# Expert attention of a two-block network: scores made once, their probabilities turned by TensorE, in head pairs

## The chip, the core and the metric

One core of one Trainium2 chip runs the whole program in one launch. The metric is the device time of that launch in microseconds. Times below are of the profiled execution or of the three timed runs, and always say which.

## What is computed

Four batches (B = 4) of 512 tokens with 128 channels pass through two blocks. The first block is a softmax attention with 16 heads (called l0 in the code), then an expert attention (ffn). The second block is a gated linear attention (gla), then a mixture of eight experts (moe). Each stage is followed by a residual sum and a layer norm. The change touches ffn alone. For one batch it is, cut to what matters (8 heads of 64, 8 experts, causal):

```python
q = (x @ w_q).reshape(b, n, HEADS, DIM_HEAD).transpose(0, 2, 1, 3)
k = (x @ w_k).reshape(b, n, HEADS, DIM_HEAD).transpose(0, 2, 1, 3)
gates = jax.nn.sigmoid((x @ w_gate).reshape(b, n, HEADS, EXPERTS).transpose(0, 2, 1, 3))
gm = jax.nn.one_hot(jnp.argmax(gates, axis=-1), EXPERTS, dtype=x.dtype) * gates
values = jnp.einsum('bhne,ehdk,bnd->bhnk', gm, value_experts, x)
sim = jnp.einsum('bhid,bhjd->bhij', q * SCALE, k)
attn = jax.nn.softmax(jnp.where(causal_mask, jnp.finfo(sim.dtype).min, sim), axis=-1)
out = jnp.einsum('bhij,bhjk->bhik', attn, values)
out = jnp.einsum('bhne,ehkd,bhnk->bhnd', gm, output_experts, out).sum(axis=1)
```

## The kernel before

Everything of a batch stays in SBUF. Every engine has its own hand-written program, and all of them follow one order. Each stage is a Python generator that is cut into units (a `yield` ends one). `unit_order` (called by `side_by_side` and that by `two_by_two`) deals the units of two stages of different batches onto the same engines, in proportion to the estimated times in `UNIT_TIMES`; A_FIRST lets the first stage run a little ahead. The program of one pair of batches is: l0 of the second batch beside ffn of the first, gla beside ffn of the second, gla beside moe, l0 of the next pair beside moe. Ahead of the first pair l0 runs alone, behind the last moe runs alone. So ffn runs four times: twice beside l0 (in the profile at 126.8 and 848 us) and twice beside gla (at 366.6 and 1087 us). "The other stage" below means that l0 or gla. Within an engine nothing overtakes: an instruction that waits on a semaphore holds up everything behind it, the other stage's included.

The other stage l0 has, for each of 64 tiles, a score matmul S (bank<-region, 72 rows) whose row maxima DVE reduces (m_tok, L1217), and a second, transposed score matmul ST (bank<-region, 75 rows) whose exponentials ACT writes (probs_a, L934). Once both run beside ffn each has one PSUM bank, so S waits for the reduction of the S before it and ST for the exponential of the ST before it. Every fourth ST is followed by four value matmuls (probs_a,vaug) in four 16-wide column strips.

ffn of one batch, `HALF` = 4 heads at a time, matmuls of PE through the helper `mm` (L535), PE transposes through `turn_tiles` (L540):
- Projections (12 matmuls, `project`): ACT rounds to fp32r, DVE makes the rest (L1286, L1289).
- Maxima: for each of 16 tiles of a half (4 heads, 4 query tiles), scores in [query, key] form (two fp32r matmuls, bank<-f_k,f_q), then DVE adds the causal cut and takes the row maximum (L1307, the result tile is scratch). The maxima are split into three bf16 parts and turned (fmT).
- Values: 32 matmuls of 512 columns against the value experts (bank<-experts,x_chan); for each token tile ACT copies the first (L992) and DVE overwrites it by predicate seven times (L1330), each waiting for the one before; POOL multiplies by the gate (L501).
- Loop over u = 0..24 for a half, two units to a step: scores once more in [key, query] form, two fp32r matmuls (bank<-f_q,f_k) and one bf16 matmul that subtracts the maximum (bank<-fmT,pick_h); ACT takes the exponential (L1003); POOL cuts the diagonal block (L513); PE multiplies with `vals`, 64 value columns and 64 columns of ones (bank<-probs_b,vals), so that rows 64 to 127 of the bank hold the sum. ACT makes the reciprocal by Ln and Exp (L1012, L1014), DVE multiplies (L1343), ACT copies to the upper rows (L1020). From u = 8 on, one chunk to a step: PE spreads the gates over the rows (`mask_rows`, bank<-gmT,pick_wide), DVE multiplies them with the head's output (L1353, g_in), PE multiplies with the output experts (bank<-tiles_b,experts, semaphore oe), 32 chunks a batch.
- The second half's projections run inside the first half's loop. Then comes the tail: copy, transposes, residual, layer norm.

## Time and profile before

| | us |
|---|---|
| timed runs, median (lowest to highest, 3 runs) | 1468.12 (1466.38 to 1469.07) |
| the profiled execution's own time | 1467.68 |
| its span in the trace | 1466.0 |
| PE busy in the span | 1196.9 (82%) |
| DVE busy | 834.7 (57%) |
| ACT busy | 507.5 (35%) |
| POOL busy | 68.1 (5%) |

Ends of matmuls are modelled and overlap the next start, so PE's busy share is more than the share in which it streams. The idle time of an engine is named by what ended it. A view of windows gives, for each stretch, its length and the busy time of PE, of PE's weight loads, DVE, ACT and POOL.

### The profile page before, as it was taken

Reading aid. Unit: us, or ns where it says so; the run is one execution under the profiler, and the core shown is the slowest. Engines: PE = TensorE matmul, PEld = TensorE weight load, DVE = VectorE, ACT = ScalarE, POOL = GpSimd, SP = SyncE. Lnnn points to the kernel's source line nnn. Section 1 sums busy time; section 2 is a strip of 40 time slices with the busy share of each in tenths; the row PEclk is TensorE's granted clock in tenths of the full one; section 3 lists DMA queues with packets and bytes.
Section 4 is the critical chain, followed back from the end, with each engine's and each line's share of the span. In section 5 each row is a group of like instructions: output and inputs, shape, how many; then the busy total and the mean of one; then the engine's idle time right before and its main releaser. Section 6 shows DMA issues by size and latency. Waiting matters only on the chain.

```text
span 1466.0 us, 17029 instructions
## 1 busy us (share of the span) xinstructions
PE 1196.9 (82%) x4392; PEld 583.5 (40%) x4392; DVE 834.7 (57%) x1833; ACT 507.5 (35%) x909; POOL 68.1 (5%) x161
## 2 busy tenths in 40 slices
PE   3875899887779898995888568988977798989797
PEld 1112443343426564552322233433434355536443
DVE  3645676724675855865653276665266766567522
ACT  1363125453403133333354421453632131342243
POOL 1000010000011010000000000100000100000000
PEclk7698899999799999998999879998998999999999
DMA  4501200000010001002200240000000100010000
GB/s 119 182 26 33 76 2 2 2 1 1 0 44 14 2 1 58 1 1 80 51 2 1 99 136 12 2 2 2 1 1 1 58 1 1 1 58 1 2 8 8
DMA packets 18830, 40.08 MB, mean 27 GB/s; under 512 B 3436, under 2 KB 15468, under 8 KB 17116
## 3 DMA queue, kind: packets, MB, share of 16 engines
q1 hardware_dynamic: 18728, 38.88, 8.5%
q8 instruction: 45, 0.74, 0.2%
q14 instruction: 57, 0.47, 0.1%
HBM read 31.29 MB, written 7.59 MB: 27 GB/s over the span
## 4 chain that ended last, share of the span: by engine, by line
issue 42%; PE 41%; DVE 9%; ACT 3%; SPq 1%; DMA 1%; POOL 1%; DVEq 0%; ACTq 0%; POOLq 0%
PE bank L535 40%; DVE m_tok L1217 2%; DVE tiles_b L1353 1%; POOL vals L501 1%; PE bank L540 1%; ACT probs_a L934 1%; SPq L342 1%; DVE ln_st_a L1159 1%; DMA experts<-w_in 1%; ACT probs_b L1003 1%; DMA k_scr<-probs_a 0%; DVE x_tok L1169 0%; DVE ln_st_b L1159 0%; ACT tiles_a L938 0%; DVE f_q L1286 0%
## 5 line engine op out<-in xcount | busy, mean ns | idle before, releaser
L535 PE MATMUL bank<-region 128*128 128x128 f32 (+3 forms) x1120 | 268.0, 347 | 80.2 <-ACT probs_a L934 28.7
L1217 DVE TENSOR_REDUCE m_tok<-bank 128x1 f32<-128x512 f32 x256 | 169.0, 686 | 121.6 <-PE bank L535 120.2
L535 PEld LDWEIGHTS bank<-region 128*128 128x128 f32 (+2 forms) x1120 | 129.3, 154 | 248.0 <-ACT probs_a L934 84.0
L934 ACT ACTIVATE probs_a<-bank 128x512 f32<-128x512 f32 x256 | 149.9, 596 | 186.0 <-PE bank L535 185.3
L535 PE MATMUL bank<-tiles_b,experts 128*128 128x512 f32 x256 | 139.7, 628 | 21.8 <-DVE tiles_b L1353 21.2
L535 PE MATMUL bank<-probs_b,experts 128*128 128x512 f32 x256 | 137.2, 618 | 13.5 <-DMA region<-k_scr 10.7
L1353 DVE TENSOR_TENSOR tiles_b<-bank,tiles_b 128x512 f32<-128x512 f32 x128 | 87.5, 686 | 103.3 <-PE bank L535 102.0
L1090 ACT ACTIVATE probs_b<-bank,b1c 128x512 f32<-128x512 f32 x128 | 87.9, 687 | 167.4 <-PE bank L535 167.4
L535 PE MATMUL bank<-x_chan,experts 128*128 128x512 f32 x256 | 137.1, 619 | 0.0
L535 PE MATMUL bank<-experts,x_chan 128*128 128x512 f32 x256 | 125.7, 642 | 6.9 <-DVE vals L1330 6.9
L1003 ACT ACTIVATE probs_b<-bank 128x512 f32<-128x512 f32 (+3 forms) x128 | 55.8, 436 | 164.3 <-PE bank L535 163.8
L1330 DVE COPY_PREDICATED vals<-oh,bank 128x512 f32<-128x512 uint32 x112 | 81.3, 726 | 40.1 <-PE bank L535 22.1
L535 PE MATMUL bank<-f_q,f_k 128*128 128x512 f32 (+3 forms) x256 | 89.0, 431 | 14.9 <-POOL vals L501 8.0
L535 PE MATMUL bank<-probs_b,vals 128*128 128x512 f32 (+3 forms) x256 | 97.5, 463 | 0.1
L535 PE MATMUL bank<-gmT,pick_wide 96*128 96x512 f32 x128 | 89.3, 698 | 0.0
L535 PE MATMUL bank<-f_k,f_q 128*128 128x128 f32 (+3 forms) x256 | 66.7, 394 | 19.2 <-DVE fm_tok L1307 10.9
L535 PEld LDWEIGHTS bank<-experts,x_chan 128*128 128x128 f32 x256 | 47.1, 201 | 81.3 <-DVE vals L1330 54.2
L1307 DVE CUSTOM_DVE_ANT_0 tiles_b<-bank,cut_row 128x128 f32<-128x128 f32 (+3 forms) x128 | 59.4, 489 | 30.1 <-PE bank L535 24.3
L535 PEld LDWEIGHTS bank<-probs_b,experts 128*128 128x128 f32 x256 | 46.7, 196 | 74.4 <-issue 48.1
L535 PE MATMUL bank<-probs_a,vaug 128*16 128x512 f32 x512 | 71.6, 633 | 2.4 <-ACT probs_a L934 2.4
L1523 DVE TENSOR_TENSOR tiles_b<-bank,tiles_b 128x512 f32<-128x512 f32 x32 | 22.0, 689 | 86.6 <-PE bank L535 81.7
L535 PEld LDWEIGHTS bank<-f_q,f_k 128*128 128x128 f32 x256 | 46.8, 205 | 50.8 <-issue 23.4
(210 smaller groups left out, 1327.7 us busy)
## 6 DMA issues: line engine op xcount, KB each, us to landing
experts<-w_in SPq DMA_DIRECT2D x4, 2048.0 KB, 7.7
k_scr<-probs_a SPq DMA_DIRECT2D x12, 384.0 KB, 4.1
experts<-ve_in SPq DMA_DIRECT2D x2, 2048.0 KB, 8.3
experts<-oe_in SPq DMA_DIRECT2D x2, 2048.0 KB, 13.4
region<-q_scr SPq DMA_DIRECT2D x4, 864.0 KB
region<-k_scr SPq DMA_DIRECT2D x4, 864.0 KB
q_scr<-probs_a SPq DMA_DIRECT2D x4, 384.0 KB, 3.4
region<-q_scr SPq DMA_DIRECT2D x4, 288.0 KB
```

The costliest lines, as they stand in the source:

```text
L342: sp.dma_start(t[:], src).then_inc(loaded, 16)
L501: pool.tensor_tensor(v, v, gsm[:, 0, heads].unsqueeze(2).to_broadcast([P, HF, FD]), ALU.mult).then_inc(s["vals_in"], 1)
L535: return pe.matmul(o, lhsT=l, rhs=r, start=start, stop=stop, skip_group_check=True)
L540: last = pe.transpose(dst[:, t * P:(t + 1) * P], src(t), w["ident"][:])
L934: act.activation(probs_a[:, j % RING_A, :], bank[st_bank(first, j)[0]][:], ACT.Exp).then_inc(s["st_exp"], 1)
L1003: act.activation(probs_b[:, j % RING, 0:n], bank[B5][:, 0:n], ACT.Exp).then_inc(s["fst_exp"], 1)
L1090: act.activation(probs_b[:, i % RING, :], bank[B3 + i % 2][:], ACT.Relu, bias=w["b1c"][:, i:i + 1]).then_inc(s["relu"], 1)
L1217: dve.tensor_reduce(m_tok[:, n:n + 1], bank[s_bank(batch, first, u, n)[0]][:], AX.X, ALU.max).then_inc(s["s_max"], 1)
L1307: dve.tensor_tensor_reduce(tiles_b[:, i % 2, 0:n], bank[B3 + u % 3][:, 0:n], w["cut_row"][:, S - n:S], 1.0, -3.4e38, ALU.add, ALU.max, fm_ ...
L1330: dve.copy_predicated(v, oh[:, heads, e].bitcast(U32).unsqueeze(2).to_broadcast([P, HF, FD]), bank[B3 + i % 3][:].rearrange("p (h k) -> p ...
L1353: dve.tensor_tensor(tiles_b[:, c % 2, :], bank[mask_bank(half, u)][:], tiles_b[:, 3 + h % 2, :], ALU.mult).then_inc(s["g_in"], 1)
L1523: dve.tensor_tensor(to, bank[B5][:], tiles_b[:, e % 2, :], ALU.mult).then_inc(s["moe_mul"], 1)
```

## The change

ffn is rewritten as one pass over head pairs (`DUO` = 2) of `STEPS` = 44 steps of two units each, after the projections and the values, which now come before any score:
- Scores are made once, in [query, key] form. DVE adds the cut and takes the negated maximum, and the sum itself is written to a ring of four tiles (`p_ring`). ACT takes the exponential in place with the maximum as bias and accumulates the row sum (f_den). PE turns the tile by one to four 128x128 transposes into bank B5, ACT copies it back (probs_b).
- The three-matmul scores in [key, query] form, the maxima's split and turn, POOL's cut and the ones in `vals` are gone. Values of two heads go into two 64-wide column strips of one bank (B6), 128 query columns at a time.
- The reciprocal of the sums is multiplied into the gates on DVE (`gate_parts`, four small instructions for each pair of heads). Ln, Exp, the multiplication and the copy to the upper rows go; one ACT copy for each pair (`heads_done`) comes. The gates are turned four times a batch instead of once.
- A chunk is one expert of a head pair; there are still 32. Banks: scores B3, gates' rows B4, turned probabilities and the later projections B5, values B6, output B7, one each, where scores had three.
- `UNIT_TIMES["ffn"]` gets 137 units in place of 189, with smaller estimates, so the other stage's units fall more densely between ffn's.

```diff
+TURN_LAG, VALUE_LAG, GATE_AT, FO_AT, MASK_LAG, OUT_LAG = 2, 4, 8, 10, 11, 12
+STEPS = CHUNKS + OUT_LAG
+LATE_PROJ = {9: 0, 11: 1, 13: 2, 17: 3, 19: 4, 21: 5}
...
+def step_times(u):
+
+    turns, scores, chunk = TURN_LAG <= u < HF * T + TURN_LAG, u < HF * T, MASK_LAG <= u < CHUNKS + MASK_LAG
+    a = 0.86 * (u >= OUT_LAG) + 0.35 * scores + 0.35 * turns
+    b = 0.35 * (VALUE_LAG <= u < HF * T + VALUE_LAG) + 0.3 * chunk + 0.86 * (u in LATE_PROJ)
+    return [max(a, 0.6), max(b, 0.7 * chunk, 0.3)]
...
-    ffn=[1] + [1.09] * (len(PROJ) + 1) + MAX_UNITS + [0.77] * (T * EF) + [1.57] * 2 + [1.84] * (2 * (TILES_H + OUT_LAG + 1))
-    + MAX_UNITS + [1.84] * (2 * (TILES_H + OUT_LAG + 1)) + [1, 1] + [1] * LN_UNITS,
+    ffn=[1] + [1.09] * (len(PROJ) + 1) + [0.86] * (T * EF) + [0.5] * 2 + [t for u in range(STEPS) for t in step_times(u)]
+    + [1, 1] + [1] * LN_UNITS,
...
-        vals = sb("vals", [P, T, HF, P])
+        vals = sb("vals", [P, T, HF, FD])
+        p_ring = sb("p_ring", [P, P_RING, S])
...
+        def tile_of(g):
+
+            duo, i = divmod(g, TILES_D)
+            t, which = divmod(i, DUO)
+            return duo, t, which, DUO * duo + which
...
-            pool.memset(vals[:, :, :, FD:P], 1.0).then_inc(const_ready, 1)
...
-                            pool.affine_select(out=probs_b[:, j % RING, 0:P], in_=probs_b[:, j % RING, 0:P],
-                                               compare_op=ALU.is_ge, fill=0.0, base=0, pattern=[[1, P]],
-                                               channel_multiplier=-1).then_inc(s["fst_cut"], 1)
...
-                            o = bank[B5][:, 0:n]
-                            mm(o, f_k[:, hh, 0, kt * P:(kt + 1) * P], f_q[:, hh, kt * P:S], True, False)
-                            mm(o, f_k[:, hh, 1, kt * P:(kt + 1) * P], f_q[:, hh, kt * P:S], False, False)
-                            mm(o, pick_h[:, hh:hh + 1].to_broadcast([PAD, P]), fmT[:, kt * P:S], False, True).then_inc(s["fst"], 1)
...
-                            mm(bank[B4 + 2 * (h % 2)][:, kt * P:S], vals[:, kt, h, :], probs_b[:, j % RING, 0:S - kt * P],
-                               kt == 0, kt == T - 1).then_inc(s["fpv"], 1)
...
+                def output(c):
+
+                    if c == 0 and batch[1] == 1:
+                        pe.wait_ge(s["ffn_done"], counter((batch[0], 0))("ffn_done", 1))
+                    pe.wait_ge(s["g_in"], at("g_in", c + 1))
+                    mm(bank[B7][:], w["oe"][:, c, :], tiles_b[:, c % 2, :], c == 0, c == CHUNKS - 1).then_inc(s["oe"], 1)
+
+                def scores(g):
+
+                    duo, t, which, h = tile_of(g)
+                    n, slot = (t + 1) * P, h % HALF
+                    if g == 0:
+                        pe.wait_ge(s["ve_sel"], at("ve_sel", T * (EF - 1)))
+                    else:
+                        pe.wait_ge(s["fs_max"], at("fs_max", g))
+                    if g % TILES_D == 0:
+                        pe.wait_ge(s["fp_lo"], at("fp_lo", 2 * DUO * (duo + 1)))
+                    mm(bank[B3][:, 0:n], f_q[:, slot, t * P:n], f_k[:, slot, 0, 0:n], True, False)
+                    mm(bank[B3][:, 0:n], f_q[:, slot, t * P:n], f_k[:, slot, 1, 0:n], False, True).then_inc(s["fs"], 1)
+
+                def turn_probs(g, u):
+
+                    t = tile_of(g)[1]
+                    pe.wait_ge(s["f_exp"], at("f_exp", g + 1))
+                    if g:
+                        pe.wait_ge(s["f_back"], at("f_back", g))
+                    if u - 1 in LATE_PROJ:
+                        pe.wait_ge(s["fp_lo"], at("fp_lo", 2 * HALF + TAKEN[LATE_PROJ[u - 1]]))
+                    for kt in range(t + 1):
+                        last = pe.transpose(bank[B5][:, kt * P:(kt + 1) * P], p_ring[:, g % P_RING, kt * P:(kt + 1) * P], w["ident"][:])
+                    last.then_inc(s["f_turn"], 1)
+
+                def values(m):
+
+                    duo, t = divmod(m, T)
+                    pe.wait_ge(s["f_back"], at("f_back", DUO * (m + 1)))
+                    if m == 0:
                         pe.wait_ge(s["vals_in"], at("vals_in", T))
...
+                    if t == 0 and duo:
+                        pe.wait_ge(s["fo_in"], at("fo_in", duo))
+                    for kt in range(t + 1):
+                        for which in range(DUO):
+                            last = mm(bank[B6][FD * which:FD * (which + 1), t * P:(t + 1) * P], vals[:, kt, DUO * duo + which, :],
+                                      probs_b[:, (DUO * m + which) % RING, kt * P:(kt + 1) * P], kt == 0, kt == t)
+                            if kt == t:
+                                last.then_inc(s["fpv"], 1)
+
+                def mask(c):
+
+                    duo, e = divmod(c, EF)
+                    if e == 0:
+                        pe.wait_ge(s["gm_sb"], at("gm_sb", duo + 1))
+                    else:
+                        pe.wait_ge(s["g_in"], at("g_in", c))
+                    mm(bank[B4][:], pick_wide[:, e].rearrange("p h k -> p (h k)"), gmT[:]).then_inc(s["mask"], 1)
+
+                for u in range(STEPS):
+                    if gates_due(u) is not None:
+                        gate_rows(gates_due(u))
+                    if u >= OUT_LAG:
+                        output(u - OUT_LAG)
+                    if u < HF * T:
+                        scores(u)
+                    if TURN_LAG <= u < HF * T + TURN_LAG:
+                        turn_probs(u - TURN_LAG, u)
+                    yield
+                    if VALUE_LAG <= u <= HF * T + 2 and u % 2 == 0:
+                        values((u - VALUE_LAG) // DUO)
+                    if MASK_LAG <= u < CHUNKS + MASK_LAG:
+                        mask(u - MASK_LAG)
+                    if u in LATE_PROJ:
+                        project(1, LATE_PROJ[u])
...
-                            act.activation(tiles_b[0:FD, 2, :], bank[B4 + 2 * (h % 2)][FD:P, :], ACT.Ln).then_inc(s["f_ln"], 1)
-                            act.wait_ge(s["f_ln"], at("f_ln", h + 1))
-                            act.activation(tiles_b[0:FD, 2, :], tiles_b[0:FD, 2, :], ACT.Exp, scale=-1.0).then_inc(s["f_rec"], 1)
...
+                def bring_back(g):
+
+                    n = (tile_of(g)[1] + 1) * P
+                    act.wait_ge(s["f_turn"], at("f_turn", g + 1))
+                    if g >= RING:
+                        act.wait_ge(s["fpv"], at("fpv", DUO * ((g - RING) // DUO + 1)))
+                    act.activation(probs_b[:, g % RING, 0:n], bank[B5][:, 0:n], ACT.Copy).then_inc(s["f_back"], 1)
+
+                def exponential(g):
+
+                    duo, t, which, h = tile_of(g)
+                    p = p_ring[:, g % P_RING, 0:(t + 1) * P]
+                    act.wait_ge(s["fs_max"], at("fs_max", g + 1))
+                    act.activation(p, p, ACT.Exp, scale=-1.0, bias=f_negmax[:, t, h:h + 1], accum_out=f_den[:, t, h:h + 1]).then_inc(s["f_exp"], 1)
...
+                    dve.tensor_tensor_reduce(p_ring[:, g % P_RING, 0:n], bank[B3][:, 0:n], w["cut_row"][:, S - n:S], -1.0, 3.4e38,
+                                             ALU.add, ALU.min, f_negmax[:, t, h:h + 1]).then_inc(s["fs_max"], 1)
...
+                    link(dve.reciprocal(f_rec[:], f_den[:, :, DUO * duo:DUO * (duo + 1)]))
+                    link(dve.tensor_tensor(gm_norm[:], gm_raw[:, :, DUO * duo:DUO * (duo + 1), :],
+                                           f_rec[:].unsqueeze(3).to_broadcast([P, T, DUO, EF]), ALU.mult))
+                    link(dve.tensor_copy(hi, gm_norm[:]))
+                    dve.tensor_tensor(lo, gm_norm[:], hi.bitcast(F32), ALU.subtract).then_inc(s["g_cut"], 1)
...
+                def weigh(c):
+
+                    duo, e = divmod(c, EF)
+                    if e == 0:
+                        dve.wait_ge(s["fo_in"], at("fo_in", duo + 1))
+                    dve.wait_ge(s["mask"], at("mask", c + 1))
+                    if c >= 2:
+                        dve.wait_ge(s["oe"], at("oe", c - 1))
+                    dve.tensor_tensor(tiles_b[:, c % 2, :], bank[B4][:], tiles_b[:, 3 + duo % 2, :], ALU.mult).then_inc(s["g_in"], 1)
```

What this moves is seen on two engines. First PE, in the first ffn beside l0, in the loop where scores and chunks run together. Before (`region` is l0's scores, `probs_a,vaug` its values; `gmT,pick_wide` spreads the gates of a chunk, `tiles_b,experts` is the output matmul that waits, by g_in, for DVE's product of a chunk):

```order
L535 MATMUL bank<-gmT,pick_wide 128x512 [waits g_in]
L754 ISA
L757 ISA [waits fo_lo]
L535 MATMUL bank<-probs_b,vals 128x512 [waits fst_cut]
L597 ISA
L535 MATMUL bank<-region 128x512 [waits st_exp]
L728 ISA
L535 MATMUL bank<-f_q,f_k 128x256 [waits fst_exp]
L535 MATMUL bank<-f_q,f_k 128x256
L535 MATMUL bank<-fmT,pick_h 128x256
L741 ISA
L535 MATMUL bank<-tiles_b,experts 128x512 [waits g_in]
```

Now:

```order
L600 ISA
L538 MATMUL bank<-region 128x512 [waits st_exp]
L743 ISA
L538 MATMUL bank<-gmT,pick_wide 128x512 [waits g_in]
L600 ISA
L538 MATMUL bank<-region 128x512 [waits st_exp]
L608 ISA
L610 ISA [waits st_exp]
L538 MATMUL bank<-probs_a,vaug 16x512 [waits o_sb]
L538 MATMUL bank<-probs_a,vaug 16x512 x3
L694 ISA
L538 MATMUL bank<-tiles_b,experts 128x512 [waits g_in]
```

In both the output matmul takes DVE's product with the gates that were spread last. Before, ffn's values and its second scores stood between the two, besides a unit of the other stage; now only a unit of the other stage does. The new scores and the transposes stand behind the output matmul.

Then ACT, same stage and same part of the loop. Before (L934 is l0's exponential, L1003 ffn's, L1012 and L1014 the reciprocal):

```order
L1003 ACTIVATE probs_b<-bank 128x384 [waits fpv]
L931 ISA
L933 ISA [waits st_out]
L934 ACTIVATE probs_a<-bank 128x512 [waits pv]
L1009 ISA
L1011 ISA [waits fpv]
L1012 ACTIVATE tiles_b<-bank 64x512 [waits fo_lo]
L1013 ISA
L1014 ACTIVATE tiles_b<-tiles_b 64x512 [waits f_ln]
L931 ISA
L933 ISA [waits st_out]
L934 ACTIVATE probs_a<-bank 128x512 [waits pv]
```

Now (L936 is l0's exponential, L999 the copy back of turned probabilities, L1006 ffn's exponential):

```order
L999 ACTIVATE probs_b<-bank 128x256 [waits fpv]
L1005 ISA
L1006 ACTIVATE p_ring,f_den<-p_ring,f_negmax 128x384 [waits fs_max]
L933 ISA
L935 ISA [waits st_out]
L936 ACTIVATE probs_a<-bank 128x512 [waits pv]
L933 ISA
L935 ISA [waits st_out]
L936 ACTIVATE probs_a<-bank 128x512 [waits pv]
L933 ISA
L935 ISA [waits st_out]
L936 ACTIVATE probs_a<-bank 128x512 [waits pv]
```

Ahead of each group of l0's exponentials ACT now has two instructions of ffn, a copy that waits for PE's transposes and an exponential that waits for DVE's maximum, and the group is of three where it was one or two.

## Rows read from the trace of the kernel before

**Rows 1.** The page: span, PE, and ffn's row maxima as a group.
```profile
span 1466.0 us, 17029 instructions
PE 1196.9 (82%) x4392; PEld 583.5 (40%) x4392; DVE 834.7 (57%) x1833; ACT 507.5 (35%) x909; POOL 68.1 (5%) x161
...
L1307 DVE CUSTOM_DVE_ANT_0 tiles_b<-bank,cut_row 128x128 f32<-128x128 f32 (+3 forms) x128 | 59.4, 489 | 30.1 <-PE bank L535 24.3
```
**Rows 2.** Windows, ffn beside l0: length, then PE, PEld, DVE, ACT, POOL busy, PEclk.
```profile
126.80:148.90 22.10, 12.68 (x35) 5.89 (x33) 17.65 (x33) 9.15 (x17) 0.00 (x0) 0.73 0.28 83
148.90:162.00 13.10, 9.52 (x39) 7.44 (x40) 8.14 (x36) 0.59 (x1) 0.00 (x0) 0.76 0.65 164
162.00:197.00 35.00, 31.67 (x73) 12.88 (x71) 22.85 (x32) 3.57 (x6) 4.17 (x4) 0.94 0.01 2
197.00:271.00 74.00, 68.45 (x261) 30.70 (x264) 49.91 (x86) 34.41 (x62) 4.68 (x16) 0.95 0.01 2
271.00:289.50 18.50, 14.70 (x82) 7.55 (x74) 13.78 (x48) 5.92 (x10) 0.00 (x0) 1.00 0.01 3
289.50:362.00 72.50, 63.89 (x254) 29.45 (x253) 23.78 (x48) 34.83 (x65) 4.68 (x16) 0.91 0.00 1
...
sum 239.80, PE 201.95 PEld 94.37 DVE 138.35 ACT 89.06 POOL 13.52; mean PE 28.85 PEld 13.48 DVE 19.76 ACT 12.72 POOL 1.93
```
**Rows 3.** Windows, ffn beside gla, same columns.
```profile
366.60:380.50 13.90, 11.40 (x30) 4.63 (x30) 11.20 (x22) 7.79 (x17) 0.00 (x0) 0.88 0.00 1
380.50:398.50 18.00, 11.84 (x55) 9.46 (x56) 12.25 (x42) 5.32 (x10) 0.00 (x0) 0.72 0.00 0
398.50:437.00 38.50, 32.29 (x67) 11.34 (x65) 28.10 (x39) 3.57 (x6) 3.37 (x4) 0.94 0.05 11
437.00:499.50 62.50, 56.66 (x237) 34.74 (x237) 40.02 (x72) 19.15 (x36) 6.61 (x17) 0.92 0.07 28
499.50:516.00 16.50, 13.54 (x69) 11.33 (x68) 13.27 (x49) 0.32 (x1) 0.00 (x0) 0.79 0.01 1
516.00:564.50 48.50, 43.29 (x180) 25.93 (x180) 26.00 (x60) 16.08 (x34) 5.45 (x16) 1.00 0.00 1
...
sum 202.90, PE 170.60 PEld 98.62 DVE 133.09 ACT 53.81 POOL 15.44; mean PE 24.37 PEld 14.09 DVE 19.01 ACT 7.69 POOL 2.21
```
**Rows 4.** Timeline, second half's loop beside l0: start, length, instruction, idle before.
```profile
326.67 0.59 PE L535 MATMUL bank<-gmT,pick_wide 96*128 96x512 f32 x1
...
327.39 0.69 DVE L1353 TENSOR_TENSOR tiles_b<-bank,tiles_b 128x512 f32<-128x512 f32 x1 [3.03 <-PE bank L535]
...
328.42 0.60 ACT L934 ACTIVATE probs_a<-bank 128x512 f32<-128x512 f32 x1
...
329.07 0.39 PE L535 MATMUL bank<-region 75*128 75x512 bf16 x1 [0.89 <-ACT probs_a L934]
...
329.98 1.02 PE L535 MATMUL bank<-tiles_b,experts 128*128 128x512 f32 x2
...
330.84 0.38 PE L535 MATMUL bank<-region 75*128 75x512 bf16 x1
...
331.15 1.05 PE L535 MATMUL bank<-probs_a,vaug 128*16 128x512 f32 x8
...
332.13 0.50 PE L535 MATMUL bank<-gmT,pick_wide 96*128 96x512 f32 x1
```
**Rows 5.** Timeline of PE: four transposes of l0.
```profile
254.18 0.60 PE L540 MATMUL bank<-ident,tiles_a 128*128 128x128 f32 x4
```
**Rows 6.** Timeline, values beside l0: predicated copies of DVE.
```profile
186.36 0.73 DVE L1330 COPY_PREDICATED vals<-oh,bank 128x512 f32<-128x512 uint32 x1 [0.24 <-DVE vals L1330]
...
187.51 0.73 DVE L1330 COPY_PREDICATED vals<-oh,bank 128x512 f32<-128x512 uint32 x1 [0.42 <-PE bank L535]
...
188.37 0.69 DVE L1217 TENSOR_REDUCE m_tok<-bank 128x1 f32<-128x512 f32 x1
...
188.98 0.71 DVE L1330 COPY_PREDICATED vals<-oh,bank 128x512 f32<-128x512 uint32 x1
```

More of the change, by code:

```diff
@@ L493, in ffn @@
                 class_b_free(pool, "ffn", batch)
[L494 removed]
+                yield from waits(2 + len(PROJ))
                 for i in range(T * EF):
@@ L1022, in ffn, with gate_rows @@
-                act.wait_ge(s["oe"], at("oe", HF * PAIRS))
+                for i in range(T * EF):
+                    if i % EF == 0:
+                        t = i // EF
+                        act.wait_ge(s["ve"], at("ve", i + 1))
+                        act.activation(vals[:, t], bank[B3 + i % 3][:].rearrange("p (h k) -> p h k", h=HF),
+                                       ACT.Copy).then_inc(s["ve_first"], 1)
+                    yield
+                yield from waits(2)
+                def gate_rows(duo):
+                    act.wait_ge(s["gm_t"], at("gm_t", duo + 1))
+                    act.activation(gmT[:], bank[B4][:], ACT.Copy).then_inc(s["gm_sb"], 1)
@@ new lines, in heads_done @@
+                def heads_done(duo):
+                    act.wait_ge(s["fpv"], at("fpv", TILES_D * (duo + 1)))
+                    if duo >= 2:
+                        act.wait_ge(s["g_in"], at("g_in", EF * (duo - 1)))
+                    else:
+                        act.wait_ge(s["g_cut"], at("g_cut", 1))
+                    act.activation(tiles_b[:, 3 + duo % 2, :], bank[B6][:], ACT.Copy).then_inc(s["fo_in"], 1)
+                for u in range(STEPS):
+                    if gates_due(u) is not None:
+                        gate_rows(gates_due(u))
+                    if TURN_LAG <= u < HF * T + TURN_LAG:
+                        bring_back(u - TURN_LAG)
+                    if u < HF * T:
+                        exponential(u)
+                    yield
+                    if u % TILES_D == FO_AT % TILES_D and u >= FO_AT and (u - FO_AT) // TILES_D < DUOS:
+                        heads_done((u - FO_AT) // TILES_D)
+                    if u in LATE_PROJ:
+                        round_proj(1, LATE_PROJ[u])
+                    yield
```

338 lines of the change are left out of this document (97 added, 241 removed).

## The prediction

> **What bounds the kernel now.** I read the page first [rows 1]: PE is busy in 82% of the span, far ahead of the others. That share holds the modelled ends of matmuls, so I asked how much of a stretch PE really streams. A 512-column pass of an f32 matmul takes 0.43 us: two of them start at 329.98 and the next matmul starts at 330.84 [rows 4], though the row says 1.02. Each record so overlaps the next by about 0.16 us. Passes of 512 columns in bf16 or fp32r take half of that, 0.21 to 0.23 us, and a 128-column f32 transpose 0.11 us ((0.60 - 0.16) / 4) [rows 5].
>
> Then the windows of the two kinds of stage that hold ffn [rows 2, 3]. Beside l0 a stage lasts 239.8 us, beside gla 202.9 us, and each occurs twice, 885 of the 1466 us. With the prices above ffn's own matmuls take 117 us of a stage: projections and gates 11, first scores 9.5, values against the experts 27.5 (32 x 0.86), second scores 14, probabilities times values 17, gates' rows 7.5, output 27.5, transposes 2. l0 adds some 46 us and gla some 24. So PE streams in about 163 of 240 us and 141 of 203 us; the rest is waits in order and time at the lower clock. No engine is full: DVE is busy in 138 and 133 us. **What bounds the stage is how the waits of two in-order programs interlock**, and the worst places are the two stretches of row maxima (148.9 to 162.0 and 271.0 to 289.5; 380.5 to 398.5 and 499.5 to 516.0), 31.6 us beside l0 and 34.5 us beside gla, for 9.5 us of ffn's matmuls; PEclk falls to 0.72 in one of them. A pattern to keep in mind is at 329.07 [rows 4]: two units of l0 stand next to each other, and the second transposed score waits for ACT's exponential of the first, 1.28 us after the first started at 327.79.
>
> **The change, part by part.** PE's work for one batch:
> - Second scores go: three passes for each of 32 tiles, of 320 columns on average, 0.145 us each: -13.9 us.
> - Values: 32 products of 320 columns, two passes, 0.54 us each, 17.2 us. Now 40 pairs of 128-column products, one pair in two column strips. l0's four strips take 1.05 us for eight passes [rows 4], where one after another they would take 3.4, so strips overlap and a pair costs 0.22 us, 8.8 in all: -8.4 us. Serial strips, the other bound, would give back 8.8 us.
> - Transposes: 80 of probabilities and 12 more of gates at 0.11: +10.1 us. The maxima's own small turns go: -0.5 us.
> Together -12.7 us for a batch. DVE loses L1343 and the splits (about 7 us) and gains 16 small instructions (about 4 us). ACT loses Ln, Exp and a copy (15 us) and gains a copy back for each tile (14 us) and eight larger copies (5 us); the exponential gets a bias and a sum, which no row prices together: between 0 and 0.25 us each, I take 0.12. POOL's cut goes from the path; it is busy 5% and gives nothing else [rows 1].
>
> What counts is the order. I lay a step of the middle part (u = 12 to 31, scores and chunks together) along the rows' durations, from the end of DVE's product at 0. Between engines 0.19 us pass after a matmul, 0.05 after the others. Output matmul 0.05 to 0.91; scores to 1.21 (two passes of 320 columns); transposes to 1.48. Beside l0 three of its units fall in most steps, two behind the transposes and one behind the gates' rows. First unit: S and ST, to 1.92. DVE takes the maximum of ffn's tile at 1.40 (0.49 [rows 1]), then l0's reduction to 2.54. ACT copies back from 1.67 to 2.11, takes ffn's exponential to 2.7 and only then l0's to 3.25. So the second unit's ST starts at 3.3, ends at 3.5; values (0.28 on average) and gates' rows to 4.03; the third unit; DVE's product at 4.2 to 4.9. PE streams 3.5 of these 4.9 us; the product is waited for 0.4 us of it, since only one unit of l0 lies between gates' rows and output, and ACT's queue costs the rest. With every fifth unit's four strips 5.15, with two units only 3.6; at 2.8 units a step 4.85. 20 steps are 97 us, with late projections and four gate turns 100. The 12 steps ahead have no chunks: maximum 0.57 and reduction 0.61 on DVE bound the first eight (1.2 to 1.3 each), two units of l0 and two projections the other four: 25 us. The 12 behind have chunks alone: output 0.86, gates' rows 0.23, product 0.69 and the passes between them, 2.05, and with some l0 units 27 us in all.
> Values phase: a predicated copy each 0.97 us (0.73 and a 0.24 wait for its own semaphore), 1.47 with a reduction between two of them (187.51 to 188.98) [rows 6]. Now some 15 reductions fall there, five before: 35 us become 40. POOL's last multiplication, once waited for, is covered by the first steps.
>
> Beside l0: 22 (projections) + 40 + 25 + 100 + 27 + 5 (tail) and 4 for the lower clock, as its share now = 223, against 239.8: **-17 us**.
> Beside gla only 1.45 units come to a step and gla has little for PE (0.65 us a step) and for ACT, but 0.84 us a unit for DVE. The ring is output 0.86, scores 0.30, transposes 0.27, values 0.28, gates' rows 0.23, product 0.69 and three passes between engines, 2.9; DVE's gla unit ahead of the product adds 0.4, gla's bursts of matmuls 0.3: 3.6 a step, 72 us, 75 with projections. Before it 24, behind it 28 (2.3 each). 14 + 41 + 24 + 75 + 28 + 5 and 2 for the clock = 189, against 202.9: **-14 us**.
> All else stands. 2 x (17 + 14) = 62 us; the profiled execution's 1467.7 us, which is within 0.5 us of the median, becomes **1406 us**.
>
> **A rule against the strips.** Behind l0's strips the gates' rows start 0.07 us before their modelled end, where 0.16 is usual [rows 4]: a change of strip width costs at most 0.1 us, 1.6 us for 16 groups in a batch. The Trainium skill (TensorEngine Tiling (Array Packing), Tiling Modes) says that a change of the tiling mode drains the engine; by that rule and this price the time would be 1412, and the trace agrees that something of that size is there.
>
> **The rivals.**
> 1. *The ring hides itself*: the waits that I add do not come on top, because l0's units slip into them as they do now, and a step costs halfway between PE's stream and mine: 4.2 and 3.1 us in 20 steps: another -13 and -10 a stage, doubled -46: 1360. For it: PE's losses in the loops now are only some 15 of 74 us [rows 2]. Against: those loops have other matmuls between gates' rows and output.
> 2. *Strips run one after another* at 128 columns, where l0's have 512 to hide loads in: 6.5 of the 8.8 us lie on the path, four times: 1432.
> 3. *The clock* (ends slower). In the stretches of maxima, where PE stood still between short scores, PEclk was 0.72 to 0.79 beside gla and 0.76 in the first beside l0; in the loops, where large matmuls follow each other, it was 0.91 to 1.00 [rows 2, 3]. The new middle part has short matmuls with a wait in every step, and the first 12 steps have hardly anything else. A step at 1.2 GHz lasts as long as its doubled stream, 7.0 and 5.2 us, so 2.1 and 1.6 us more than at 2.4 GHz. The gain of 31 us a pair is gone when 8 to 9 of the 32 steps from u = 12 on run so in each stage; with 16 of 32 the time is 1406 + 2 x 16 x 3.7 = 1524. Against: the loop from 289.5 to 362.0 waits in nearly every step too and still had 0.91 [rows 2], and the four transposes at 254.18 ran at the full rate [rows 5].
> 4. *Even*: l0's units next to each other cost what the maxima's stretches gave; steps of 5.6 and 4.2 us: 1460 to 1471.
>
> **Chances.** Forecast 0.54; the ring hides itself 0.13; serial strips 0.16; even 0.05; clock 0.12. All but the clock and most of "even" are faster. A measurement of this kernel can tell some 0.2% (3 us) from no change: faster 0.83, same 0.04, slower 0.13. The range goes from 1364 to 1466: it takes in both bounds of the strips, of ACT's exponential (0.25 us in 64 heavy steps of a pair, at most 26 us) and most of rival 1, and leaves out the clock.
>
> **What would show it.** Right: no stretch of maxima; predicated copies at 1.47 us beside l0; mask to mask 4.9 us beside l0 and 3.6 beside gla in the middle part; two-strip products in which two records start within 0.02 us; idle time of PE ended by DVE's product (L1347) near 10 us a stage; stages of 223 and 189 us. Wrong: PEclk under 0.85 in the middle part (rival 3), products at 0.44 us a pair (rival 2), steps under 4.3 us beside l0 (rival 1), or a wait that I do not name, such as bank B5's turn, copy, projection, rest, turn.

## The result, and the profile after

The changed kernel takes 1549.01 us (median of 4 runs, 1542.58 to 1550.12), the kernel before 1468.59 us on the same chip. The ratio is 1.054 (95% interval 1.051 to 1.057): **5.4% slower**, 80 us. The prediction was 1406 us, faster. The profiled execution has a span of 1547.0 us, against 1466.0 [rows 1]. One execution of run 2 below (1634.1 us) and one of the kernel before (1493.12 us), both at a lower granted clock than the rest, are left out of the medians and ratios.

The stages that hold ffn, as windows. The columns are those of [rows 2]; behind PEclk stand the share in which the DMA engines were busy and GB/s. First beside l0, cut at projections, values, the 11 steps ahead of the first gates' rows, the middle part (gates' rows start, scores still run), the steps behind the last scores, and the tail:

```profile
126.30:148.10 21.80, 12.49 (x34) 6.12 (x33) 16.01 (x30) 8.00 (x14) 0.00 (x0) 0.73 0.30 85
148.10:185.60 37.50, 33.58 (x83) 13.08 (x82) 31.15 (x47) 2.98 (x5) 3.27 (x4) 0.99 0.22 58
185.60:216.40 30.80, 25.80 (x123) 14.66 (x123) 17.95 (x47) 15.74 (x42) 0.89 (x1) 0.72 0.01 2
216.40:345.00 128.60, 97.15 (x452) 44.27 (x452) 55.75 (x126) 57.04 (x124) 0.00 (x0) 0.93 0.01 1
345.00:384.20 39.20, 29.39 (x132) 13.34 (x130) 13.49 (x33) 9.62 (x19) 0.00 (x0) 0.94 0.00 1
...
sum 262.50, PE 199.59 PEld 91.91 DVE 136.60 ACT 93.97 POOL 4.17; mean PE 33.26 PEld 15.32 DVE 22.77 ACT 15.66 POOL 0.69
```

The same cuts beside gla:

```profile
388.80:403.00 14.20, 13.38 (x38) 6.72 (x39) 9.93 (x19) 7.20 (x15) 0.00 (x0) 0.81 0.01 2
403.00:451.40 48.40, 35.85 (x91) 12.63 (x90) 38.07 (x52) 7.38 (x14) 4.70 (x4) 1.00 0.00 0
451.40:477.80 26.40, 19.39 (x125) 14.89 (x125) 14.70 (x45) 12.71 (x36) 1.22 (x1) 0.87 0.22 81
477.80:568.30 90.50, 69.49 (x373) 44.82 (x374) 51.98 (x134) 27.21 (x72) 0.00 (x0) 0.96 0.00 1
568.30:600.00 31.70, 21.79 (x97) 10.87 (x95) 13.44 (x32) 4.57 (x10) 0.00 (x0) 1.00 0.00 1
...
sum 216.80, PE 162.07 PEld 91.33 DVE 130.37 ACT 60.65 POOL 5.92; mean PE 27.01 PEld 15.22 DVE 21.73 ACT 10.11 POOL 0.99
```

The first is 22.7 us longer than before, the second 13.9 us [rows 2, 3]. The second pair of batches takes 265.3 and 218.6 us where the kernel before took 239.0 and 202.0. Together that is 79.5 of the 81 us; the other stages stand. The middle part, 20 steps, takes 6.4 us a step beside l0 and 4.5 beside gla. PE is busy for less time than before; it waits longer. Which waits, the groups of PE say (busy, mean ns, then idle time ahead by what ended it). After:

```profile
L538 PE MATMUL bank<-region 128*128 128x128 f32 (+3 forms) x1120 | 274.1, 350 | 119.6 <-ACT probs_a L936 52.7 <-DVE m_tok L1223 32.7 <-DMA region<-k_scr 18.7
L538 PE MATMUL bank<-tiles_b,experts 128*128 128x512 f32 x256 | 157.4, 700 | 73.9 <-DVE tiles_b L1347 73.8
L538 PE MATMUL bank<-experts,x_chan 128*128 128x512 f32 x256 | 127.4, 614 | 20.9 <-DVE vals L1309 20.9
```

And before:

```profile
L535 PE MATMUL bank<-region 128*128 128x128 f32 (+3 forms) x1120 | 268.0, 347 | 80.2 <-ACT probs_a L934 28.7 <-DMA region<-k_scr 18.6 <-DVE m_tok L1217 14.2
L535 PE MATMUL bank<-tiles_b,experts 128*128 128x512 f32 x256 | 139.7, 628 | 21.8 <-DVE tiles_b L1353 21.2
```

The output's wait for DVE's product grew by 52 us, l0's waits for its own exponential and reduction by 42 us. Most of the first stands beside gla: of the 73.9 us a stage there has 17.2 in the middle part and 9.0 behind it, a stage beside l0 3.2 and 7.5. (With PE's turn of the gates, which waits for the same product, the middle parts have 19.0 and 4.8 us.) Where it comes from shows the timeline of one step beside gla:

```profile
516.28 1.02 PE L538 MATMUL bank<-tiles_b,experts 128*128 128x512 f32 x2
516.74 0.91 PE L538 MATMUL bank<-f_k,f_q 128*128 128x384 f32 x2
517.49 0.38 PE L719 MATMUL bank<-ident,p_ring 128*128 128x128 f32 x2
...
517.94 0.56 DVE L1324 CUSTOM_DVE_ANT_0 p_ring<-bank,cut_row 128x384 f32<-128x384 f32 x1 [1.20 <-PE bank L719]
...
518.17 0.50 PE L538 MATMUL bank<-gmT,pick_wide 128*128 128x512 f32 x1
...
518.42 0.88 DVE L1446 TENSOR_TENSOR region<-region 128x256 f32<-128x256 f32 x2
...
519.53 0.69 DVE L1347 TENSOR_TENSOR tiles_b<-bank,tiles_b 128x512 f32<-128x512 f32 x1 [0.23 <-DVE region L1446]
520.28 1.77 PE L538 MATMUL bank<-tiles_b,experts 128*128 128x512 f32 x2 [1.60 <-DVE tiles_b L1347]
```

Read it as a ring: output (516.28), the scores behind it (to 517.49), DVE's maximum of these scores (517.94), then gla's two operations, and only then the product (519.53), for which the next output waits (520.28). That is 4.0 us. The line of the maximum names the turns (L719) as what ended its wait. By the kernel's code the maximum waits for turns issued two steps earlier and for the scores of its own step, so what it waited for here are the scores, whose modelled end is 517.65. The gates' rows were there at 518.67; they are not what the product waits for. It stands in DVE's queue behind work that itself waits for scores which PE issues *after the output*.

Beside l0 the other wait is as plain, two units of l0 next to each other and ACT with four jobs in between:

```profile
305.10 0.38 PE L538 MATMUL bank<-region 75*128 75x512 bf16 x1
...
305.38 0.60 ACT L999 ACTIVATE probs_b<-bank 128x512 f32<-128x512 f32 x1 [1.81 <-PE bank L719]
305.88 0.39 ACT L1006 ACTIVATE p_ring<-p_ring,f_negmax 128x128 f32<-128x128 f32 x1
306.17 0.19 ACT L1006 ACTIVATION_READ_ACCUMULATOR p_ring<-p_ring,f_negmax 128x1 f32 x1
306.26 0.59 ACT L936 ACTIVATE probs_a<-bank 128x512 f32<-128x512 f32 x1
306.90 0.39 PE L538 MATMUL bank<-region 75*128 75x512 bf16 x1 [1.42 <-ACT probs_a L936]
306.99 0.53 PE L538 MATMUL bank<-gmT,pick_wide 128*128 128x512 f32 x1
307.41 0.60 ACT L936 ACTIVATE probs_a<-bank 128x512 f32<-128x512 f32 x1 [0.56 <-PE bank L538]
307.65 0.69 DVE L1347 TENSOR_TENSOR tiles_b<-bank,tiles_b 128x512 f32<-128x512 f32 x1 [2.26 <-PE bank L538]
308.06 0.39 PE L538 MATMUL bank<-region 75*128 75x512 bf16 x1 [0.54 <-ACT probs_a L936]
```

### The profile page after: what moved, and what is told of

It is laid out like the page before. It is cut to its first block, busy times and chain, and to the rows that moved or that the text cites. A ratio compares the mean times of both kernels' runs of the same rounds, so it can differ in the third digit from the quotient of the medians.

```text
span 1547.0 us, 17580 instructions
## 1 busy us (share of the span) xinstructions
PE 1182.7 (76%) x4728; PEld 566.9 (37%) x4728; DVE 825.1 (53%) x1823; ACT 532.5 (34%) x1085; POOL 27.7 (2%) x31
## 4 chain that ended last, share of the span: by engine, by line
PE 57%; DVE 22%; issue 9%; ACT 6%; DMA 2%; SPq 1%; DVEq 1%; ACTq 0%
PE bank L538 53%; DVE tiles_b L1347 4%; DVE vals L1309 3%; ACT probs_a L936 3%; DVE m_tok L1223 2%; PE bank L543 2%; PE bank L719 2%; DMA experts<-w_in 1%; SPq L356 1%; DMA k_scr<-probs_a 1%; DVE ln_st_a L1165 1%; DVE region L1446 1%; DVE f_q L1288 1%; DVE p_ring L1324 1%; DVE x_tok L1175 1%
## 5 line engine op out<-in xcount | busy, mean ns | idle before, releaser
L538 PE MATMUL bank<-region 128*128 128x128 f32 (+3 forms) x1120 | 274.1, 350 | 119.6 <-ACT probs_a L936 52.7
L538 PE MATMUL bank<-tiles_b,experts 128*128 128x512 f32 x256 | 157.4, 700 | 73.9 <-DVE tiles_b L1347 73.8
L936 ACT ACTIVATE probs_a<-bank 128x512 f32<-128x512 f32 x256 | 149.1, 593 | 154.9 <-PE bank L538 154.8
L1324 DVE CUSTOM_DVE_ANT_0 p_ring<-bank,cut_row 128x128 f32<-128x128 f32 (+3 forms) x128 | 62.9, 491 | 155.1 <-PE bank L538 85.9
L999 ACT ACTIVATE probs_b<-bank 128x128 f32<-128x128 f32 (+3 forms) x128 | 55.9, 437 | 225.3 <-PE bank L719 225.1
L538 PE MATMUL bank<-f_k,f_q 128*128 128x128 f32 (+3 forms) x256 | 112.2, 524 | 14.1 <-DVE f_negmax L1324 10.8
L1006 ACT ACTIVATE p_ring<-p_ring,f_negmax 128x128 f32<-128x128 f32 (+3 forms) x128 | 71.6, 560 | 74.4 <-DVE f_negmax L1324 70.6
L538 PEld LDWEIGHTS bank<-tiles_b,experts 128*128 128x128 f32 x256 | 42.1, 203 | 124.5 <-DVE tiles_b L1347 117.7
L538 PEld LDWEIGHTS bank<-f_k,f_q 128*128 128x128 f32 x256 | 52.9, 223 | 73.1 <-issue 55.1
L538 PE MATMUL bank<-gmT,pick_wide 128*128 128x512 f32 x128 | 74.8, 585 | 0.8 <-ACT gmT L991 0.8
L538 PEld LDWEIGHTS bank<-experts,x_chan 128*128 128x128 f32 x256 | 43.4, 190 | 83.3 <-DVE vals L1309 64.9
```

What stands on the lines that cost most here:

```text
L538: return pe.matmul(o, lhsT=l, rhs=r, start=start, stop=stop, skip_group_check=True)
L936: act.activation(probs_a[:, j % RING_A, :], bank[st_bank(first, j)[0]][:], ACT.Exp).then_inc(s["st_exp"], 1)
L999: act.activation(probs_b[:, g % RING, 0:n], bank[B5][:, 0:n], ACT.Copy).then_inc(s["f_back"], 1)
L1006: act.activation(p, p, ACT.Exp, scale=-1.0, bias=f_negmax[:, t, h:h + 1], accum_out=f_den[:, t, h:h + 1]).then_inc(s["f_exp"], 1)
L1324: dve.tensor_tensor_reduce(p_ring[:, g % P_RING, 0:n], bank[B3][:, 0:n], w["cut_row"][:, S - n:S], -1.0, 3.4e38, ALU.add, ALU.min, f_negma ...
```

## The experiments

Four readings of the lost time. **A**: units of the other stage stand too densely in the steps and wait for each other. **B**: the output waits for the product; B1 because too little of PE's work lies between gates' rows and output, B2 because the product is late in DVE's queue. **C**: ACT is overloaded, by the row sums among others. Ratios are to the kernel before on the same chip.

**1. Output one step later**, the ring of two tiles still holds:

```diff
-TURN_LAG, VALUE_LAG, GATE_AT, FO_AT, MASK_LAG, OUT_LAG = 2, 4, 8, 10, 11, 12
+TURN_LAG, VALUE_LAG, GATE_AT, FO_AT, MASK_LAG, OUT_LAG = 2, 4, 8, 10, 11, 13
```

> OUT_LAG 13: the output product comes one step later, so a whole step lies between DVE's product and the output that needs it. Theory A (units of the other stage that stand next to each other in a step wait for each other, on their own single banks): the 73.9 us of waits before the output go, but the waits for probs_a and m_tok take their place, 1540 to 1555 us. Theory B (the short cover between gates' rows and output sets the step): most of the 73.9 us comes off the time, 1475 to 1500 us. Theory C (ACT is overloaded by exponentials with their sums): as A, 1545 us.

Measured: 1468.68 us, ratio 0.999 (0.997 to 1.001). The whole loss is gone, 80 us, more than the 73.9 us of the wait and than the 1475 to 1500 us that theory B gave. Of PE's groups:

```profile
L538 PE MATMUL bank<-region 128*128 128x128 f32 (+3 forms) x1120 | 269.7, 346 | 120.1 <-ACT probs_a L936 50.4 <-DVE m_tok L1223 29.7 <-DMA region<-k_scr 18.6
L538 PE MATMUL bank<-tiles_b,experts 128*128 128x512 f32 x256 | 135.7, 612 | 0.1
```

The waits of l0 did not grow in its place, which was theory A's expectation, and theory C's 1545 us are missed too. The middle parts, first beside l0, then beside gla:

```profile
215.10:331.90 116.80, 86.82 (x448) 40.52 (x448) 55.63 (x126) 55.93 (x122) 0.00 (x0) 0.99 0.01 2
```
```profile
461.80:530.70 68.90, 63.27 (x371) 42.87 (x372) 49.48 (x129) 26.63 (x69) 0.00 (x0) 1.00 0.00 1
```

The one beside gla went from 90.5 to 68.9 us; the prediction had 75 with the late projections. The one beside l0 went from 128.6 to 116.8 us, and only 4.8 of that had been waits for DVE's product: PE was busy for 97.2 us of it and now for 86.8, at a granted clock of 0.99 for 0.93. So not all of the 80 us is the wait itself. In the whole span PE's idle time fell by 49 us and its busy time by 32 (1182.7 to 1150.9), while the mean clock rose from 0.907 to 0.921. Run 10 opens the same ring without that rise.

**2. More units of the other stage in the values**, 13 of l0 and 7 of gla:

```diff
-    ffn=[1] + [1.09] * (len(PROJ) + 1) + [0.86] * (T * EF) + ...
+    ffn=[1] + [1.09] * (len(PROJ) + 1) + [1.45] * (T * EF) + ...
```

> The estimate of a value unit 0.86 becomes 1.45, so 13 units of l0 and 7 of gla move from the steps to the value products. Theory A: beside l0 such a unit costs 0.5 us behind a predicated copy and about 1.3 us in a step, -10 us a stage; beside gla the two are even: 1525 to 1535 us, and the step of the middle part beside l0 falls from 6.4 to about 5.8 us. Theory B: the steps keep their length, the values get longer, 1545 to 1560 us. Theory C: a little less, 1540 us.

Measured: 1613.32 us, ratio 1.097 (1.092 to 1.102), against all three. The values beside l0 grew by 12 us (49.5), 0.9 a unit and not 0.5; the middle part shrank by 4 us only (124.2), and the output's wait rose from 73.9 to 93.3 us, as it would if the units that I took away had been its cover. The mean clock fell from 0.907 to 0.876, and how much of the 64 us is the clock's and how much the waits' these runs don't separate.

**3. No row sums:**

```diff
-  act.activation(p, p, ACT.Exp, scale=-1.0, bias=f_negmax[:, t, h:h + 1], accum_out=f_den[:, t, h:h + 1])
+  act.activation(p, p, ACT.Exp, scale=-1.0, bias=f_negmax[:, t, h:h + 1])
```

> The exponential of ffn accumulates no row sum (f_den is a constant, so the division by the sums is left out of the result). The sum's record takes 0.19 us of ACT, 128 times, 24 us. Theory A and B: ACT has slack in most steps, 1540 to 1549 us. Theory C: all of it and the waits behind it, 1515 to 1530 us.

Measured: 1553.91 us, ratio 1.058 (1.050 to 1.065), no change that can be told. The exponential itself has the same mean (559 ns and 560 ns), and the 24.0 us of the sums' own records are hidden. Theory C falls for the sums; for ACT as a whole it fell with run 1, which left ACT's work as it was.

**4. Three units in a step** (a `yield` more on PE, ACT and DVE ahead of the turn, with its share of the estimate):

```diff
                         scores(u)
+                    yield
                     if TURN_LAG <= u < HF * T + TURN_LAG:
...
```

> A step has three units (output and scores; turn; values, gates' rows and projection) in place of two, so units of the other stage can stand one by one between them. Theory A: half of the 24 us in which PE waits for probs_a and m_tok in the middle part beside l0 goes, 1515 to 1530 us. Theory B: the distance from gates' rows to output has one unit of the other stage as before, 1542 to 1552 us. Theory C: 1545 us.

Measured: 1541.13 us, ratio 1.046 (1.041 to 1.051), 8 us less than the change. Waits for probs_a fell from 52.7 to 34.5 us, but the output's rose from 73.9 to 86.6. The middle part beside l0 shrank from 128.6 to 116.4 us (clock 0.97 for 0.93) and the one beside gla grew from 90.5 to 99.5 (0.91 for 0.96): gained in one stage, mostly paid back in the other.

**5. Both, the later output and three units:**

> OUT_LAG 13 and three units in a step. With the wait for the product gone, what is left beside l0 is that PE waits 26.7 us of the middle part for m_tok and probs_a. Theory A for this rest (l0's units next to each other): half of it goes, middle part 117 to 105 us, in all 1440 to 1452 us. Rival (the rest is ACT's and DVE's queues, which spreading doesn't shorten): 1462 to 1472 us.

Measured: 1437.57 us, ratio 0.978 (0.969 to 0.986): 31 us below run 1, a little more than expected. Beside l0 the middle part takes 107.4 us and the part behind it 31.9, where run 1 had 116.8 and 37.1:

```profile
215.60:323.00 107.40, 88.18 (x447) 40.51 (x446) 54.79 (x125) 53.70 (x122) 0.00 (x0) 0.97 0.01 2
323.00:354.90 31.90, 27.96 (x135) 12.51 (x133) 13.58 (x33) 10.21 (x20) 0.00 (x0) 1.00 0.00 1
```

Beside gla nothing is gained (some 195 us a stage for 191.5). So A is true of a part of what is left beside l0, and the time of the whole kernel shows it once the ring is open.

**6. Gates' rows ahead of the values** in the second unit (the two blocks change places on PE), OUT_LAG 12:

> OUT_LAG 12 as in the change, but in a step's second unit the gates' rows stand ahead of the values, which so cover DVE's product. There are 16 groups of values in a batch, 0.22 to 0.88 us long, 0.55 on average, 35 us in four batches. Theory B: that much of the waits before the output goes, 1510 to 1520 us. Theory A, or anything else that came with the later output in the first run (a shifted deal of units): 1540 to 1550 us.

Measured: 1544.51 us, ratio 1.044 (1.036 to 1.053). Expected from B was 1510 to 1520; the time is in the other range, that of A or of something else that came with run 1. The wait fell by 7.5 us only, to 66.4; the middle part beside gla went from 90.5 to 86.4 us. Beside l0 its wait of 4.8 us in the middle part did go (0.4 left), but there PE spent 30 us at the lower clock for 19 before, and the part takes 126.0 us for 128.6. Beside gla the wait in the middle part hardly moved (19.0 to 18.0 us): more cover alone isn't what this stage lacks.

**7 and 8. The deal again, with the later output:** 1.15 and 0.60 in place of 0.86.

> OUT_LAG 13 and 1.15 for a value unit: 7 units of l0 and 4 of gla move from the steps to the values. With the wait for the product gone, a unit of l0 costs 0.5 us behind a copy and over 1 us in a step: theory A 1450 to 1460 us. If a unit costs the same in both places: 1465 to 1470 us. If the steps can hide it better, 1475 us or more.

> The opposite of the run before: 0.6 for a value unit, 7 units of l0 and 7 of gla move from the values to the steps. Theory A: 1475 to 1485 us. Beside gla alone it may gain, since DVE is the bound of the value products there (8.8 us of waits for vals): -3 us a stage. If the steps hide units better: 1450 to 1460 us.

Measured: 1441.34 us, ratio 0.978 (0.972 to 0.983), and 1468.51 us, ratio 0.998 (0.995 to 1.001). Moving units to the values, which as a larger move lost 64 us under the closed ring, gives 27 us now, more than theory A's 1450 to 1460. Part of it may be the clock, 0.932 in the mean for run 1's 0.921. Moving them away costs nothing that can be measured, where theory A had 1475 to 1485 us; that miss stays open.

**9. Gates' rows at the end of the first unit**, DVE unchanged. This tells B1 from B2:

```diff
                         turn_probs(u - TURN_LAG, u)
+                    if MASK_LAG <= u < CHUNKS + MASK_LAG:
+                        mask(u - MASK_LAG)
                     yield
...
```

> OUT_LAG 12; the gates' rows move on PE from the second unit of a step to the end of its first (behind the turn), DVE's order stays (maximum, the other stage's units, product). So another unit and the values lie between gates' rows and output. Theory B1 (the output waits because too little of PE's work lies behind the gates' rows): the middle parts lose most of their 48 us of waits for tiles_b, 1500 to 1515 us. Theory B2 (the product stands in DVE's queue behind the maximum and the other stage's unit, and those behind the scores, which come after the output: that ring sets the step beside gla): the 38 us beside gla stay, 1530 to 1545 us. The last 12 steps are the same in both.

Measured: 1506.20 us, ratio 1.024 (1.016 to 1.032). That lies in B1's range, but the waits say that each is right in its own stage. Beside l0 the middle part's wait for tiles_b went (it takes 115.7 and 119.4 us, run 1's 116.8 and 120.7): B1. Beside gla 16.2 of the 19.0 us stayed: B2. The middle part there:

```profile
465.00:548.10 83.10, 64.31 (x372) 43.01 (x373) 50.62 (x131) 27.44 (x72) 0.00 (x0) 1.00 0.00 1
```

Of the 43 us that this run gains over the change, the output's wait gives 17 (73.9 to 56.9). Where PE got quicker, as beside gla (69.5 us busy, now 64.3), the clock rose too (0.96 to 1.00); the rest isn't taken apart. A step beside gla:

```profile
502.08 1.02 PE L538 MATMUL bank<-tiles_b,experts 128*128 128x512 f32 x2
...
502.54 0.91 PE L538 MATMUL bank<-f_k,f_q 128*128 128x384 f32 x2
...
503.43 0.48 PE L538 MATMUL bank<-gmT,pick_wide 128*128 128x512 f32 x1
503.73 0.56 DVE L1324 CUSTOM_DVE_ANT_0 p_ring<-bank,cut_row 128x384 f32<-128x384 f32 x1 [1.20 <-PE bank L719]
504.22 0.88 DVE L1446 TENSOR_TENSOR region<-region 128x256 f32<-128x256 f32 x2
505.32 0.69 DVE L1347 TENSOR_TENSOR tiles_b<-bank,tiles_b 128x512 f32<-128x512 f32 x1 [0.23 <-DVE region L1446]
...
506.07 1.12 PE L538 MATMUL bank<-tiles_b,experts 128*128 128x512 f32 x2 [1.80 <-DVE tiles_b L1347]
```

The gates' rows end at 503.91, 1.41 us before the product starts: it comes no sooner, and output to output is 3.99 us, as at 516.28 above.

**10. The product ahead of the maximum** on DVE, and the gates' rows ahead of the output on PE, OUT_LAG 12:

```diff
                 for u in range(STEPS):
+                    if MASK_LAG <= u < CHUNKS + MASK_LAG:
+                        weigh(u - MASK_LAG)
                     if u < HF * T:
                         maximum(u)
...
```

> OUT_LAG 12; gates' rows ahead of the output on PE, and on DVE the product ahead of the maximum, both in the first unit. The product no longer stands behind the scores of its own step, and the output has nearly a step of cover. Theory B2: the waits for tiles_b fall from 74 to under 15 us, as with the later output, though the maximum comes 0.7 us later: 1465 to 1485 us. If the first run's gain came from something else of it (45 steps in place of 44, another deal of units): 1520 us or more.

Measured: 1479.28 us, ratio 1.006 (1.003 to 1.010), 70 us less than the change:

```profile
L538 PE MATMUL bank<-region 128*128 128x128 f32 (+3 forms) x1120 | 274.9, 352 | 126.2 <-ACT probs_a L936 54.8 <-DVE m_tok L1223 37.0 <-DMA region<-k_scr 18.6
L538 PE MATMUL bank<-tiles_b,experts 128*128 128x512 f32 x256 | 142.3, 640 | 0.1
```

The output's wait is 0.1 us. The ring opens without a 45th step or another deal, and with nearly the change's mean clock (0.910 for 0.907), so the 70 us come with the ring. A stage beside gla takes 191.4 us, run 1's number to 0.1, for 216.8 in the change. Its middle part went from 90.5 to 71.3 us; 5.3 of these 19.2 us are PE's busy time, at a clock of 1.00 for 0.96. Beside l0 it takes 257 us for run 1's 249.4 and the change's 262.5, and its middle part still takes 128.7 us at a clock of 0.91: there, taking the output's wait away shortened nothing. Against run 1 l0's scores wait 12 us more in the whole span (7.3 for m_tok, 4.4 for probs_a), and the clock in that middle part is 0.91 for 0.99; which of the two makes the 10 us between the runs isn't shown.

**11. Runs 1, 4 and 7 together:**

> OUT_LAG 13, three units in a step, and 1.15 for a value unit, the three that gained, together. Theory A for the rest: the two gains beside l0 are of the same waits (m_tok, probs_a), so they add in part: 1415 to 1430 us. If three units had already taken all that the deal can give: 1435 to 1440 us.

Measured: 1438.75 us, ratio 0.977 (0.969 to 0.984). That is the rival's range, 1435 to 1440, and not theory A's. The middle part beside l0 is down to some 102 us, but the 11 steps ahead of it take 34 to 37 us; the two gains are mostly one gain.

**12. Both heads in one strip** (later output as in run 1):

```diff
-  last = mm(bank[B6][FD * which:FD * (which + 1), t * P:(t + 1) * P], vals[...
+  last = mm(bank[B6][0:FD, t * P:(t + 1) * P], vals[...
```

> OUT_LAG 13, and both heads' products with the values go to the same 64 columns of TensorE (rows 0 to 63 of the bank), so that they can't overlap; the second head's sum overwrites the first's, which leaves half of the heads' outputs out of the result. There are 40 pairs in a batch. If two strips overlap and a pair took 0.22 us, a pair now takes 0.44: 35 us more of PE's work in four batches, of which the stages beside gla, where PE waits little with this lag, show nearly all and those beside l0 about half: 1468.7 becomes 1485 to 1505 us. If the strips ran one after another anyway (rival 2 of the prediction): 1465 to 1472 us.

Measured: 1499.35 us, ratio 1.020 (1.017 to 1.023), 31 us above run 1. The group of run 1, then that of this run:

```profile
L538 PE MATMUL bank<-probs_b,vals 128*64 128x128 f32 x640 | 55.4, 308 | 0.0
```
```profile
L538 PE MATMUL bank<-probs_b,vals 128*64 128x128 f32 x640 | 87.5, 286 | 0.0
```

32 us more of PE (35 expected), and 31 us more of time. Two strips do overlap, and with the ring open this work of PE counts nearly in full.

## Why the prediction was wrong

- **PE's work fell** as forecast. With the ring open (run 1) PE is busy for 190.6 us of a stage beside l0 (202.0 before) and for 157.4 beside gla (170.6) [rows 2, 3], 11 and 13 us less; forecast were 12.7. In the change itself the fall is hidden in part (199.6 and 162.1). Projections took 21.8 and 14.2 us (22 and 14 predicted), values beside l0 37.5 (40). Strips overlap at the price that the sum used; rival 2 is false (run 12). What a change of strip width costs no run isolates.
- **The step that failed** is the ring beside gla, "2.9; DVE's gla unit ahead of the product adds 0.4", which with 0.3 for bursts made 3.6 a step. I summed the ring along PE's queue and let DVE's queue add a remainder. From the start of the turns to the start of the product that sum has 0.27 + 0.28 + 0.23 + 0.19 + 0.4 = 1.37 us. The trace has 2.04 (517.49 to 519.53), and all of it lies in DVE's queue: 0.45 until the maximum starts, where I had 0.19; 0.48 of maximum; and 1.11 of gla's two operations with the wait behind them, where I had 0.84. My own prices laid along that queue would already have given 1.52. So turns, values and gates' rows, which I had counted, lie off the ring, and the maximum and gla's unit, which I had counted as 0.4, are on it. The step shown takes 4.0 us without a burst, for 3.3; the 20 steps take 90.5 us for 75. Opening the ring takes them to 68.9 (run 1) and 71.3 (run 10).
- **The size of it.** The prediction had 10 us of waits for the product in a stage, 40 in all. The trace has 73.9, and opening the ring gave 70 us (run 10) to 80 us (run 1, with a higher clock). Each stage beside gla gives 25 of them, the two together 51.
- **Beside l0** the sentence "the product is waited for 0.4 us of it, since only one unit of l0 lies between gates' rows and output" did not fail: 4.8 us in 20 steps, 0.24 each. What failed there is the rest of the step. The middle part takes 128.6 us for 100, and 128.7 with the ring open at much the same clock (0.91, run 10). PE waits 26.0 us of it for m_tok and probs_a, where "ACT's queue costs the rest" had about 20. PE is busy for 97.2 us, where the sum had a stream of 3.5 a step; busy time holds modelled ends, and the clock was 0.93. I had seen the pattern of two units next to each other [rows 4] and priced it for one place in a step. In run 1 these waits are 26.7 us, in run 5, with the units spread, 15.7, and the middle part takes 107.4 us. The other 7 us over the forecast stay open. The Trainium skill (Perfetto Trace Analysis, Matmuls) wants independent groups of matmuls to rotate through banks, so that the emptying of one overlaps the next. The trace agrees in so far as l0, with a single bank, shows the wait: a score matmul starts 1.42 us late because ACT has yet to empty the bank (306.90).
- **Smaller terms**: the part ahead of the middle 30.8 and 26.4 us for 25 and 24, beside l0 at a clock of 0.72. The part behind it took 39.2 and 31.7 for 27 and 28, and the ring is in it: 7.5 and 9.0 us of waits before the output, and 34.0 and 23.9 us in run 10. Values beside gla took 48.4 for 41, with 10.4 us of waits for DVE's copies; 24 of gla's units fall there by the deal. No run isolated the first and the last of these.
- **ACT's exponential**, 0 to 0.25 us each: the sum adds a record of 0.19 us, and without it the time is the same (run 3). The bound of 26 us for it does not follow from its factors, which give 32, or 17 above the 0.12 that was taken. Likewise ffn's matmuls add up to 116 us and not 117. Neither moves the forecast.
- **Rivals.** The clock (rival 3) would have ended on the right side for the wrong reason: the middle parts had 0.93 and 0.96, and the kernel 0.907 for 0.911 before. Rival 4's steps (5.6 and 4.2 us) came nearest, and its cause, l0's units next to each other, is part of what happened beside l0; the time lies beyond them and beyond the range. A ring that DVE's queue sets, the larger part of what happened beside gla, was in none of them.
- Of the 143 us between 1406 and the profiled execution (1548.82), 70 to 80 are the ring. The other 60 to 70 lie mostly beside l0: in run 1 a stage takes 249.4 us there for the 223 predicted, and 191.5 beside gla for 189. Runs 5 and 7 each take back about 30 of them. What is left (the 11 steps at a low clock ahead of the middle, the values beside gla) stays open.

## What to carry to other kernels

When a change folds two loops into one, draw the ring of each step through **every** in-order queue, not through the bounding engine alone: follow the result that the next step waits for back along its own engine and ask whether anything ahead of it there depends on work behind the waiting instruction. If so, try one step of lag, or the result moved ahead in that queue: here the first gave 80 us and the second 70, while some 50 us of saved PE work had not shown in the time at all.

Tune a deal of independent units with such rings open. Units moved out of the steps cost 64 us with the ring closed, and a smaller move the same way gave 27 us with it open; the two moves differ in size as well, so this is a hint and not a proof. Spreading the units, the same edit in both, gave 8 us with the ring closed and 31 with it open (runs 4 and 5). The variants with the later output and either three units or 1.15 for a value unit (1437.57 and 1441.34 us) are 7% faster than the changed kernel and 2.2% faster than the kernel before, with intervals that reach from 1.4 to 3.1% and from 1.7 to 2.8%.
